# Row maxima negated on GpSimd instead of VectorE, with three reorderings around them, in a transformer block

**Trace summary.** The page is one execution under the profiler, slowest core; times in us unless marked ns, Lnnn a source line. Parts: engine busy times, 40 slices in busy tenths (PEclk is TensorE's granted clock), DMA queues, the critical chain, the costliest instruction groups (busy, mean ns, idle before and its releaser), DMA issues.

```text
span 919.1 us, 13284 instructions
## 1 busy us (share of the span) xinstructions
PE 835.3 (91%) x4876; PEld 588.9 (64%) x4876; DVE 548.5 (60%) x901; ACT 447.4 (49%) x587; POOL 330.5 (36%) x344
## 2 busy tenths in 40 slices
PE   0799898999989899988899889997989999999997
PEld 0588787877778687633433343432768888888885
DVE  5877888877346676867988888990461111112232
ACT  6867777776516132325777777878221111111110
POOL 5787888879910354610432342222010000000000
PEclk9899999999999999967999999999899999999999
DMA  7433444335247021303110111000202222234555
GB/s 187 145 114 138 161 160 158 139 144 206 111 176 242 12 80 47 104 13 94 37 33 5 36 36 33 6 1 2 93 0 92 92 92 92 91 98 152 204 188 183
DMA packets 38539, 91.86 MB, mean 100 GB/s; under 512 B 12478, under 2 KB 21438, under 8 KB 31308
## 3 DMA queue, kind: packets, MB, share of 16 engines
q1 hardware_dynamic: 38460, 91.01, 29.1%
q10 hardware_dynamic: 16, 0.01, 0.0%
HBM read 62.29 MB, written 28.45 MB: 99 GB/s over the span
## 4 chain that ended last, share of the span: by engine, by line
PE 60%; DVE 19%; ACT 7%; issue 6%; POOL 5%; DMA 1%; SPq 0%; DVEq 0%; POOLq 0%; ACTq 0%
DVE maxima L1184 8%; PE ps L1350 7%; PE ps L1351 7%; PE ps L1352 7%; PE ps L1574 6%; PE ps L1501 5%; PE ps L1368 4%; PE ps L1370 4%; PE ps L1369 4%; PE ps L1559 2%; ACT lines L850 2%; DVE ps L1055 2%; DVE ps L1051 2%; POOL w_scaled L698 2%; PE ps L1584 1%
## 5 line engine op out<-in xcount | busy, mean ns | idle before, releaser
L1184 DVE TENSOR_REDUCE maxima<-ps 128x1 f32<-128x512 f32 (+3 forms) x320 | 184.3, 630 | 29.8 <-PE ps L1507 19.6
L982 ACT ACTIVATE probs<-ps,qk_unscale 128x1024 f32<-128x1024 f32 (+1 forms) x192 | 164.2, 899 | 72.6 <-PE ps L1559 70.9
L1350 PE MATMUL ps<-xT_hi,wT 128*128 128x512 f32 x448 | 180.6, 403 | 11.7 <-DVE wT L1063 5.8
L1351 PE MATMUL ps<-xT_hi,wT 128*128 128x512 f32 x448 | 177.7, 397 | 0.0
L1352 PE MATMUL ps<-xT_lo,wT 128*128 128x512 f32 x448 | 177.6, 396 | 0.0
L1071 DVE TENSOR_TENSOR hid<-silu_g,ps 128x512 f32<-128x512 f32 (+1 forms) x56 | 38.3, 685 | 137.9 <-PE ps L1352 137.1
L806 POOL TENSOR_SCALAR_AFFINE_SELECT probs<-probs 128x256 f32<-128x256 f32 x128 | 51.5, 407 | 184.6 <-ACT probs L982 184.5
L1501 PE MATMUL ps<-stack_k,stack_q 48*128 48x512 f16 (+3 forms) x384 | 109.0, 350 | 7.1 <-DVE maxima L1184 4.8
L1350 PEld LDWEIGHTS ps<-xT_hi,wT 128*128 128x128 f32 x448 | 86.2, 192 | 32.4 <-DVE wT L1063 8.6
L864 ACT ACTIVATE silu_g<-ps 128x512 f32<-128x512 f32 x56 | 33.2, 592 | 136.2 <-PE ps L1352 136.1
L1352 PEld LDWEIGHTS ps<-xT_lo,wT 128*128 128x128 f32 x448 | 86.1, 192 | 18.7
(11 more groups left out here) (131 smaller groups left out, 1360.0 us busy)
## 6 DMA issues: line engine op xcount, KB each, us to landing
wT<-weights_split SPq DMA_DIRECT2D x35, 1024.0 KB, 4.7
weights_split<-wT SPq DMA_DIRECT2D x21, 1024.0 KB, 3.9
codes<-in_L_ffn_gate_q SPq DMA_DIRECT2D x14, 256.0 KB, 3.3
codes<-in_L_ffn_up_q SPq DMA_DIRECT2D x14, 256.0 KB, 3.8
codes<-in_L_ffn_down_q SPq DMA_DIRECT2D x14, 256.0 KB, 3.1
raw_w<-in_L_attn_qkv_w SPq DMA_DIRECT2D x4, 768.0 KB, 6.2
stack_q<-qk_rows SPq DMA_DIRECT2D x42, 64.0 KB
stack_k<-qk_rows SPq DMA_DIRECT2D x42, 64.0 KB
```

What stands on the lines that cost most here:

```text
L982: act.activation(probs[step % 3][pair][:, :, c:HALF], ps[:, 2 * pair:2 * pair + 2, c:HALF], ACT.Exp, scale=qk_unscale[:, 1:2]).then_inc(ex ...
L1184: dve.tensor_reduce(maxima[:, c // BANK, st, heads[0]:heads[-1] + 1:2], ps[:, side_bank(item), 0:len(heads) * width].rearrange("p (j n) -> ...
L1350: pe.matmul(bank, w[0], xT_hi[:, kt, cols], start=kt == 0, stop=False)
L1351: pe.matmul(bank, w[1], xT_hi[:, kt, cols], start=False, stop=False)
```

**Starting point.**

| | before |
| --- | --- |
| median of 3 runs | 920.08 us (919.88 to 920.57) |
| the profiled execution | 920.82 us, span 919.1 us |
| PE busy | 835.3 us (91%) |
| DVE busy | 548.5 us (60%) |
| ACT busy | 447.4 us (49%) |
| POOL busy | 330.5 us (36%) |
| 480 to 570 us | of 90 us: PE 81.91 busy, DVE 77.88, ACT 66.49, POOL 31.71; granted clock 0.94 |
| 570 to 600 us | of 30 us: PE 28.20 busy, DVE 27.32, ACT 24.07, POOL 7.30; granted clock 1.00 |
| 400 to 420 us | granted clock 0.50 |

**Task.**

```python
def attention(hidden_states, qkv_w, qkv_b, out_w, out_b):      # S = 1024, E = 512, H = 32, D = 16
    qkv = hidden_states @ qkv_w + qkv_b
    q, k, v = jnp.split(qkv, 3, axis=-1)                       # reshaped to heads
    q = _rope(q, cos, sin)
    k = _rope(k, cos, sin)
    scores = jnp.einsum('bqhd,bkhd->bhqk', q, k) * scale
    scores = scores + (1.0 - causal) * MASK_VAL
    probs = jax.nn.softmax(scores, axis=-1)
    ctx = jnp.einsum('bhqk,bkhd->bqhd', probs, v).reshape(b, s, e)
    return ctx @ out_w + out_b

def ffn(x, gate_q, gate_absmax, up_q, up_absmax, down_q, down_absmax):
    Wg, Wu, Wd = dequant_nf4(gate_q, ...), dequant_nf4(up_q, ...), dequant_nf4(down_q, ...)
    return silu(x @ Wg.T) * (x @ Wu.T) @ Wd.T

x = x + 0.5 * ffn(_layernorm(x), ...)
x = x + attention(_layernorm(x), ...)
x = x + 0.5 * ffn(_layernorm(x), ...)
```

**Modification.**

`negate_max` moves from VectorE to GpSimd and takes three operations through a float32 tile in place of two. VectorE keeps the maximum of the two key halves (`row_max`). The first turn of a group's maxima (`max_rows`, half 0) comes after six further max tiles in place of three. GpSimd's bias additions and weight splits follow the negation of the low half in the same groups. The two fills of the padding of the values (`v_ext`) move from behind the rotation to the middle of it. The projection tiles from the ninth query or key tile on take other PSUM banks, so that the last three value tiles are in banks 2, 3 and 4, and the first scores wait for the users of their own banks only; the wait for all values and the padding moves to the first product with the values.

```diff
--- before.py
+++ after.py
@@ -140,6 +140,7 @@
 
 
         max_rows = [at(f"max_rows{half}", (178, 176)[half], [2 * GH, HALF], F16) for half in range(2)]
+        neg_scaled = at("neg_scaled", 179, [P, 2, HT, GH], F32)
         out_bias = at("out_bias", 162, [P, E], F32)
         stack_q = [at(f"stack_q{n}", kib, [P, 2, S], F16) for n, kib in enumerate((0, 16, 28))]
         stack_k = [at(f"stack_k{n}", kib, [P, 2, S], F16) for n, kib in enumerate((8, 116, 36))]
@@ -395,7 +396,7 @@
                 while k < len(work) and (sum(cost[:k]) * sum(columns) < sum(cost) * sum(columns[:n + 1])):
                     side.append(work[k])
                     k += 1
-                    if k == NMAX_LOW + 3:
+                    if k == NMAX_LOW + 6:
                         side.append(("max_rows", g + 1, 0))
                 if n == (0 if g > 0 else HT - 1):
                     side.insert(1, ("max_rows", g, 1))
@@ -435,7 +436,7 @@
         def qkv_slot(item):
 
             k = [other for other in QKV_PLAN if other[0] in ("qk", "v")].index(item)
-            return k, 2 + k % 6 if k < QKV_LOW else (k - QKV_LOW) % 5
+            return k, 2 + k % 6 if k < QKV_LOW else (k - QKV_LOW + 3) % 5
 
         def wait_apart(eng, signal, count):
 
@@ -789,13 +790,35 @@
                 pool.tensor_tensor(qk_lo[i % 3][:, :], turned[i % 3][:, :], qk_hi[i % 3][:, :], ALU.subtract
                                    ).then_inc(qk_lo_ready, 1)
 
+            def negate_max(g, half):
+
+                k = 2 * g + half
+                if half == 0:
+                    pool.wait_ge(side_taken["dve"], side_count(("max", g, NMAX_LOW - 1)))
+                    top_of_row = maxima[:, 0, 0:HT, :]
+                else:
+                    pool.wait_ge(row_max_step, g + 1)
+                    top_of_row = row_max[:, :, :]
+                if g > 0:
+                    pool.wait_ge(side_taken["act"], side_count(("max_rows", g - 1, half)))
+                pool.tensor_scalar(neg_scaled[:, half, :, :], top_of_row, -1.0 / ROW_UNIT, 0.0, ALU.mult, ALU.add
+                                   ).then_inc(neg_max_ready, 1)
+                pool.wait_ge(neg_max_ready, 3 * k + 1)
+                pool.tensor_copy(neg_max[:, half, :, :, 0], neg_scaled[:, half, :, :]).then_inc(neg_max_ready, 1)
+                pool.wait_ge(neg_max_ready, 3 * k + 2)
+                pool.tensor_tensor(neg_max[:, half, :, :, 1], neg_scaled[:, half, :, :], neg_max[:, half, :, :, 0], ALU.subtract
+                                   ).then_inc(neg_max_ready, 1)
+
             by_cosine(0)
             for i in range(1, QK_UNITS):
                 by_cosine(i)
+                if i == QK_UNITS - 1:
+                    negate_max(0, 0)
                 rope_lo(i - 1)
+                if i == HT:
+                    pool.memset(v_ext[:, :, :, D:D + 1], 1.0).then_inc(v_padded, 1)
+                    pool.memset(v_ext[:, :, :, D + 1:32], 0.0).then_inc(v_padded, 1)
             rope_lo(QK_UNITS - 1)
-            pool.memset(v_ext[:, :, :, D:D + 1], 1.0).then_inc(v_padded, 1)
-            pool.memset(v_ext[:, :, :, D + 1:32], 0.0).then_inc(v_padded, 1)
 
             for kind, g, *rest in ATTEND:
                 if kind == "score" and DIAG[rest[0]]:
@@ -805,8 +828,10 @@
                     wait_apart(pool, exp_done, 2 * NPV * g + 2 * n + pair + 1)
                     pool.affine_select(out=tile, in_=tile, compare_op=ALU.is_ge, fill=0.0, base=0,
                                        pattern=[[0, 2], [1, P]], channel_multiplier=-1).then_inc(diag_masked, 1)
-                if kind == "score" and 1 <= g <= KT and rest == [HT + 1, 1]:
-                    c = g - 1
+                if kind == "max" and (g, rest[0]) != (0, NMAX_LOW - 1) and rest[0] in (NMAX_LOW - 1, NMAX - 1):
+                    negate_max(g, int(rest[0] == NMAX - 1))
+                if kind == "max" and 2 <= g <= KT + 1 and rest[0] == NMAX_LOW - 1:
+                    c = g - 2
                     pool.wait_ge(out_bias_loaded, 16)
                     for st in (2 * c, 2 * c + 1):
                         pool.tensor_tensor(xres[:, st, :], xres[:, st, :], out_bias[:, :], ALU.add).then_inc(bias_added, 1)
@@ -1181,30 +1206,19 @@
                 item = ("max", g, n)
                 st, c, width, heads = MAX_TILES[n]
                 dve.wait_ge(side_ready, SIDE_AT[item] + 1)
+                if n == 0 and g > 0:
+                    dve.wait_ge(neg_max_ready, 6 * g - 5)
+                if n == NMAX_LOW and g > 0:
+                    dve.wait_ge(row_max_step, g)
                 dve.tensor_reduce(maxima[:, c // BANK, st, heads[0]:heads[-1] + 1:2],
                                   ps[:, side_bank(item), 0:len(heads) * width].rearrange("p (j n) -> p j n", n=width),
                                   AX.X, ALU.max).then_inc(side_taken["dve"], 1)
-                if n in (NMAX_LOW - 1, NMAX - 1):
-                    negate_max(g, int(n == NMAX - 1), side_count(item))
-
-            def negate_max(g, half, taken):
-
-                k = 2 * g + half
-                dve.wait_ge(side_taken["dve"], taken)
-                if half == 0:
-                    top_of_row = maxima[:, 0, 0:HT, :]
-                else:
-                    top_of_row = row_max[:, :, :]
+                if n == NMAX - 1:
+                    dve.wait_ge(side_taken["dve"], side_count(item))
+                    if g > 0:
+                        dve.wait_ge(neg_max_ready, 6 * g - 2)
                     dve.tensor_tensor(row_max[:, :, :], maxima[:, 0, HT:ST, :], maxima[:, 1, HT:ST, :], ALU.max
                                       ).then_inc(row_max_step, 1)
-                    dve.wait_ge(row_max_step, g + 1)
-                if g > 0:
-                    dve.wait_ge(side_taken["act"], side_count(("max_rows", g - 1, half)))
-                dve.tensor_scalar(neg_max[:, half, :, :, 0], top_of_row, -1.0 / ROW_UNIT, None, ALU.mult
-                                  ).then_inc(neg_max_ready, 1)
-                dve.wait_ge(neg_max_ready, 2 * k + 1)
-                dve.scalar_tensor_tensor(neg_max[:, half, :, :, 1], top_of_row, -1.0 / ROW_UNIT, neg_max[:, half, :, :, 0],
-                                         ALU.mult, ALU.subtract).then_inc(neg_max_ready, 1)
 
             dve.wait_ge(squares_summed, 1)
             dve.tensor_reduce(norm_squared[:, 0:1], ps[:, 2, 0:KT + 1], AX.X, ALU.add).then_inc(norm_taken, 1)
@@ -1512,7 +1526,7 @@
             def turn_max_rows(g, half):
 
                 item = ("max_rows", g, half)
-                pe.wait_ge(neg_max_ready, 2 * (2 * g + half) + 2)
+                pe.wait_ge(neg_max_ready, 3 * (2 * g + half) + 3)
                 wait_side_bank(item)
                 for t in range(HT):
                     ins = pe.matmul(ps[0:2 * GH, side_bank(item), t * P:(t + 1) * P],
@@ -1550,10 +1564,11 @@
                         pe.wait_ge(max_rows_in[half], 64 * (g + 1))
                     if e >= 2:
                         pe.wait_ge(exp_done, e - 1)
-                    elif pair == 0:
-                        pe.wait_ge(qk_biased, QK_UNITS)
-                        pe.wait_ge(v_taken, ST)
-                        pe.wait_ge(v_padded, 2)
+                    else:
+                        for bank in (2 * pair, 2 * pair + 1):
+                            last, n_last = [other for other in QKV_PLAN if other[0] in ("qk", "v")
+                                            and qkv_slot(other)[1] == bank][-1]
+                            pe.wait_ge(qk_biased if last == "qk" else v_taken, n_last + 1)
                     for j in range(2):
                         rows = slice(j * SLOT, j * SLOT + KB)
                         ins = pe.matmul(ps[:, 2 * pair + j, c:HALF], stack_k[g % 3][rows, pair, kt * P:(kt + 1) * P],
@@ -1565,7 +1580,10 @@
                     half, kt = PV_STEPS[n]
                     c = first_col(half, kt)
                     step = NPV * g + n
-                    if kt == 0 and 2 * g + half > 0:
+                    if step == 0:
+                        pe.wait_ge(v_taken, ST)
+                        pe.wait_ge(v_padded, 2)
+                    elif kt == 0:
                         pe.wait_ge(ctxT_taken, 2 * g + half)
                     if DIAG[n]:
                         pe.wait_ge(diag_masked, 2 * NDIAG * g + 2 * sum(DIAG[:n + 1]))
```

**Forecast.** TensorE and VectorE were both taken as near their limit in attention. Stall and dips 8.1, VectorE's relief 1.5, head 1.5 and fill 0 summed to 11.1 us; 9.5 was kept, giving 910.5 us, range 905.5 to 916.

**After the run.** New time over old: 1.0162, so slower.

The changed kernel takes 935.03 us (933.21 to 936.79, 4 runs) where the kernel before takes 919.98: a ratio of 1.0162, 95% interval 1.0146 to 1.0178. The profiled execution took 933.21 us with a span of 931.5 us, 12.4 us longer than the span before.

A forecast was written before the change was run, and what follows sets the result against it.

The forecast's parts named there:

- puts it ahead of the additions on GpSimd: Attention groups: negation leaves VectorE and runs before GpSimd's bias additions, its three operations with hand-overs taking 0.9 us.
- strongest case for slower: Fill delays rotation, TensorE waits for banks, clock falls earlier and longer, groups' dips stay: 923 us; slower given 0.04.
- the late turn: Low half's maxima turned three tiles of some 0.6 us later; with negation moved, TensorE's stall should go.
- stall and clock dips: Four groups with bias additions: TensorE's 1.96 us loader wait and the clock dip behind it should go, 8.1 us.
- VectorE's relief: Attention groups: VectorE loses some 0.8 us of work a group, counted as 0.2 a group, 1.5 us in all.
- The head, 1.5 us: Start of attention: first score no longer waits for the last value tile, slow negation leaves VectorE; 1.5 us together.
- about as much again: At the head, a gain about equal to the idle 0.99 us, added to it; together written as 1.5 us.

**Why the prediction was wrong.**

The prediction was 910.5 us, with 905.5 to 916 as its range and 0.93 for faster; measured were 935.03, a ratio of 1.0162 (1.0146 to 1.0178) to the kernel before.

**The main cause.** The change moves GpSimd's bias additions and weight splits, 4.3 us in each of four groups, from behind the last mask of the low half to between the two masks of its last diagonal tile. GpSimd takes its work in order, so the product with the values waits 4.48 us for the second mask, and TensorE's clock then falls: a mean of 0.90 over these groups. They take 34.3 us each. With the additions alone put back behind the mask and all else of the change kept, the groups take 27.8 us at a clock of 1.00, and the kernel takes 911.0 us where the kernel before took 918.4 in the same series of runs (0.9913, 0.9893 to 0.9933). Of the 6.5 us that the move costs a group, 4.1 are idle time of TensorE (5.7 us against 1.6), and the other 2.4 are longer matmuls (28.6 us busy against 26.2), which go with the lower clock. With the additions alone moved ahead in the kernel before, it takes 928.6 us (1.0104, 1.008 to 1.0127), some 10 us more. In the changed kernel the same move costs some 23 us, by the ratios 1.0162 with it and 0.9913 without: the kernel before already had a wait for VectorE's negation in these groups, and the wait for the mask falls partly into it.

**The step that failed** is "puts it ahead of the additions on GpSimd", taken as if only the negation moved. The sum has no term for the additions, though the diff moves them as well. I compared the additions with the turn of the maxima and never asked what else stands behind them in GpSimd's list. The additions hang on the twelfth max tile, which stands in step 3 of a group between the first score pair and the second; the mask of that second pair comes after. The trace before showed the two masks (0.77 us) directly ahead of the additions, so the order could be read there. The prediction's own strongest case for slower, in which the fill of the values' padding delays the rotation and TensorE waits for banks, was not what came: the fill took 3.39 us in the rotation, and the ninth query or key tile was taken 39.8 us after the first, against 41.3 us before.

**The gain in the groups: right in size, with the wrong share for the late turn.** The prediction counted 8.1 us for stall and clock dips gone in four groups, and 0.2 us in each for VectorE's relief: 8.9 us. Without the misplaced additions these four take 111.3 us in place of 120.3, a gain of 9.0. The stall was smaller than it was read: 1.96 us is the idle time of the weight load, and the matmul itself waited 1.49. In a 30.4 us group TensorE stood idle 2.7 us and was busy 27.7; in a group without additions 1.7 and 26.4. So 1.0 us of the excess of 2.4 was idle time and 1.4 the clock. What brings the gain is that VectorE no longer negates beside GpSimd's additions; in groups without additions the same move brought 0.2 us. The turn three tiles later, put alone into the kernel before, made it no faster (922.2 us, 1.0034, 1.001 to 1.0059): VectorE still spent 1.6 us on the negation, TensorE waited 1.40 us for a free bank of a max tile instead, and the clock still stood at 0.94 in these groups. With the negation on GpSimd, the additions behind the mask and the turn early, the kernel took 911.3 us.

**VectorE's relief of 0.2 us a group: right.** Groups without additions went from 28.0 to 27.85 us.

**The head, 1.5 us: about that, and in large part given back.** The prediction added an idle time of 0.99 us and "about as much again", which makes 2.0 and not the 1.5 that it wrote. From the last query or key tile on ScalarE to the first exponential, the kernel before took 16.5 us, and 15.0 with the turn alone later and 14.3 with the additions alone ahead. The changed kernel took 13.2, and 13.2 and 14.8 with the additions put back, with the late and the early turn. That is a mean gain of 1.5, but the two sets overlap, and no run separates the new banks, the narrower waits, the fill and the first negation. The first group, from that exponential to its last context tile, took 50.5, 51.6 and 50.7 us with the old head and 51.9, 51.9 and 51.9 with the new: 1.0 lost on the mean. The prediction had nothing for it but the 0.2 a group. TensorE's idle time in it grew from 5.7 to 7.4 us between the kernel before and the changed one, and 0.9 of that stands before the two turns of the high half of the rows, which wait for the negation:

```profile
411.99 0.59 PE L1518 MATMUL ps<-ident_f,neg_max 128*8 128x128 f16 x4 [1.38 <-DVE neg_max L1206]
...
443.80 0.39 PE L1518 MATMUL ps<-ident_f,neg_max 128*8 128x128 f16 x4 [0.52 <-DVE neg_max L1206]
```

```profile
406.69 0.59 PE L1532 MATMUL ps<-ident_f,neg_max 128*8 128x128 f16 x4 [1.82 <-POOL neg_max L809]
...
439.45 0.39 PE L1532 MATMUL ps<-ident_f,neg_max 128*8 128x128 f16 x4 [0.96 <-POOL neg_max L809]
```

The first two rows are of the kernel before, the last two of the changed one: three steps on GpSimd keep the turn waiting some 0.4 us longer than VectorE's two. The rest of the growth is open. With the additions put back the kernel gains 0.87%, 8.0 us of 920, close to the 9.5 of the prediction; the misplaced block is what turned that around.

**What to carry to other kernels.**

Before work is moved in the list of an engine that takes it in order, read which instructions it passes, and who waits for each of those: here a block of 4.3 us passed one mask of 0.4 us, and the product behind it waited. Of several moves in one change, the one that looks like housekeeping can set the result. A stall of TensorE, which writes into a few rotating buffers, isn't removed by asking for VectorE's result later while VectorE stays away from the buffers as long: the stall moves to the next buffer.

**What the runs showed of the hardware.**

A small VectorE instruction on values in SBUF can take several times as long beside GpSimd's work. The second step of the negation (128x16 values) took 0.18 us in groups without the additions and 1.20 us beside them. The first step, on the maxima of the low half, took 0.40 us in either kind of group, where it ran before the additions began, and 1.27 us beside them once they had been moved ahead. Four reductions of 512 columns from PSUM took 2.51 us beside the weight splits that follow the additions, and 2.50 us away from them. The Trainium skill, "SBUF — State Buffer", section "Who interferes with whom", states that a VectorE instruction with two SBUF inputs contends with a GpSimd instruction that reads SBUF, that `tensor_scalar` can in its two-port modes, and that `tensor_reduce` never does on trn2; the numbers agree. GpSimd's small steps are slower beside VectorE's as well: its three steps of the negation took 0.65, 0.54 and 0.73 us beside VectorE's work on the rotation, and 0.20, 0.20 and 0.22 in the groups, beside VectorE's reductions from PSUM.

The clock followed even short waits of TensorE. Matmul waits of 1.40 and 1.49 us a group went with a mean of 0.94, one of 4.48 us with 0.90, and without either it was 1.00. The length of the waits alone doesn't give it: two waits of 2.35 and 0.41 to 0.64 us a group (with the additions alone moved ahead in the kernel before) went with 0.89 to 0.90 in three groups and 0.95 in one, and the first group with additions in the kernel before had its 1.49 us wait at 1.00, and took 29.0 us, not 30.4.
